# Binary convolution and wavelet block on one core: two packed pairs, six x slots, and a new order on SyncE, ScalarE and VectorE

## The chip, the cores and the metric

The kernel runs on one core of a Trainium2 chip. The metric is the device time of one execution in microseconds. Before the change it is 590.9 us, the median of 3 runs (589.91 to 591.27).

## The reference

The input x is 32 images of 64 channels and 56 x 56 pixels, float32. Two blocks follow each other:

```python
# block 0: three binary 3x3 convolutions of one binary activation
out = sign(x + bias0)
s = conv3x3(out, sw0) + conv3x3(shift4(out, 1), sw1) + conv3x3(shift4(out, 3), sw2)   # sw = mean|w| * sign(w)
x = prelu(bn(s) + x + bias1) + bias2
# block 1: Haar wavelet, two attentions, projection, inverse wavelet, residual
fused = relu(bn1(conv1x1(haar_dwt(x), fusion_w, fusion_b)))
sp = sigmoid(conv7x7([mean over channels, max over channels])) * fused
ch = sigmoid(mlp(mean over pixels of sp) + mlp(max over pixels of sp))
proj = relu(bn2(conv1x1(ch * sp, proj_w, proj_b)))                                     # 4 x 64 channels
out = haar_idwt(proj) + x
```

shift4 rolls one quarter of the channels down, one up, one right and one left, by 1 or by 3 pixels.

## The kernel before, in words

The 32 images are worked on as 16 pairs. 128 partitions hold 64 channels of the upper and of the lower half of an image; two images lie side by side in a slot of `xin`, of which there are five (SLOTS).

The signs of the two images of a pair are packed into one fp16 number each, 1536 times one plus the other, so one convolution serves both images. ScalarE makes the signs (`signs`, L387, into `sgn`), and VectorE packs them (`pack`, L538, L553, into `pk`, rows with a margin of 3 columns). SyncE then builds three planes per pair by DMA, one for each shift v = 0, 1, 2; two pairs have planes at once (`pp`). `base_plane` (L246) copies pk four times into plane 0, whose second 64 partitions hold the same rows moved up by one. `column_shifts` (L264) copies two quarters of the channels, moved sideways, from pk into plane v. `row_shifts` (L277) copies the other two quarters from plane 0 once this has landed (L285). `upper` (L291) copies partitions 0 to 63 of plane v into 64 to 127 once all eight copies have landed (L296).

TensorE convolves in six steps j of a pair (`conv`, L761), two for each plane. ScalarE rounds the result to one image's part (`quotients`, L401, into `qb`), TensorE subtracts it (`correct`, L784), and VectorE adds the one part from PSUM (`add_a`, L628) and the other from qb (`add_b`, L640) to x in place. Each step j of conv waits for the add_a two steps earlier, since PSUM holds two steps.

Then follow, one to three pairs later, `negative` (ScalarE, L446) and `prelu` (VectorE, L652), the fusion on TensorE (L834), transposes, the reductions over channels (L661) and pixels (L682), the two attentions, the projection (L888), `bands` (ScalarE, L414), and the inverse wavelet: `first_stage` on GpSimd (L357) for two bands and on VectorE (L690) for the other two, `second_stage` on VectorE (L704) into `res`, `add_identity` on GpSimd (L369), and `store` (L300). `res` has one tile for each image of a pair; second_stage waits until the store of the pair before has landed (L713).

Every engine has one queue, worked in the order in which the program writes it: the loops at L326 (SyncE), L378 (GpSimd), L500 (ScalarE), L728 (VectorE) and L906 (TensorE). A wait in a queue holds all that is behind it. The waits that the change touches are these:

```python
dve.wait_ge(s_roll[q][v - 1], 128 * ((pair - 1) // 2) + 128)   # L548, pack: copies of the pair before
act.wait_ge(s_pk, 3 * pair)                                    # L397, signs: pack of the pair before
sp.wait_ge(s_st[im], 32 * (pair - SLOTS) + 32)                 # L238, load: stores of the slot's last pair
sp.wait_ge(s_pk, 3 * pair + 3)                                 # L251, base_plane: this pair's pack
```

All DMAs are issued by SyncE, 28 for each pair: 2 loads, 4 of the base plane, 8 column copies, 8 row copies, 2 uppers and 4 stores.

## Time and profile before

| | |
|---|---|
| median of 3 runs | 590.9 us (589.91 to 591.27) |
| the profiled execution | 593.01 us |
| its span, first to last instruction | 591.2 us |
| mean granted TensorE clock | 0.892 |
| TensorE busy (matmul) | 441.7 us, 75% |
| VectorE busy | 465.1 us, 79% |
| ScalarE busy | 299.5 us, 51% |
| GpSimd busy | 233.9 us, 40% |
| DMA queue of SyncE | 96.18 MB, 74.5% of 16 engines' span |

The span is the stretch that the instructions of the trace cover; the execution's own time has 1.8 us around it. A busy share is an average over the start, the steady stretch and the tail, so the rows below are read by stretch. An operation's row gives the idle time of its engine ahead of it and what ended that. A DMA's row in SyncE's queue gives the time of its issue; when its data has landed is told by the view of the DMA issues or by the wait that it ends.

### The profile page before, as it was taken

Reading aid. Unit: us, or ns where it says so; the run is one execution under the profiler, and the core shown is the slowest. Engines: PE = TensorE matmul, PEld = TensorE weight load, DVE = VectorE, ACT = ScalarE, POOL = GpSimd, SP = SyncE. Lnnn points to the kernel's source line nnn. Section 1 sums busy time; section 2 is a strip of 40 time slices with the busy share of each in tenths; the row PEclk is TensorE's granted clock in tenths of the full one; section 3 lists DMA queues with packets and bytes.
Section 4 is the critical chain, followed back from the end, with each engine's and each line's share of the span. In section 5 each row is a group of like instructions: output and inputs, shape, how many; then the busy total and the mean of one; then the engine's idle time right before and its main releaser. Section 6 shows DMA issues by size and latency. Waiting matters only on the chain. (4 is left out here: it accounts for less than half of the span.)

```text
span 591.2 us, 10538 instructions
## 1 busy us (share of the span) xinstructions
PE 441.7 (75%) x4320; PEld 256.3 (43%) x4320; DVE 465.1 (79%) x423; ACT 299.5 (51%) x358; POOL 233.9 (40%) x77
## 2 busy tenths in 40 slices
PE   0557689898887969787786969688887969795540
PEld 0324354555453535454353535445453635452310
DVE  1527686989796989969696989949996979989545
ACT  4132556656653656465564646446664546362430
POOL 4000000262552627344362627333552827362562
PEclk9978999989996999889898999869997989896655
DMA  8858887878777887878878888978778888560343
GB/s 232 183 108 184 157 177 154 167 177 184 161 174 154 207 170 207 165 170 178 164 186 159 203 171 208 174 175 180 165 168 161 200 171 208 83 140 16 94 109 109
DMA packets 26832, 96.85 MB, mean 164 GB/s; under 512 B 8616, under 2 KB 9008, under 8 KB 26784
## 3 DMA queue, kind: packets, MB, share of 16 engines
q1 hardware_dynamic: 26784, 96.18, 74.5%
q8 instruction: 34, 0.56, 0.4%
q14 instruction: 14, 0.11, 0.1%
HBM read 27.82 MB, written 25.69 MB: 91 GB/s over the span
## 5 line engine op out<-in xcount | busy, mean ns | idle before, releaser
L779 PE MATMUL cv<-planes,wl 128*64 128x385 f16 (+1 forms) x2304 | 226.0, 351 | 66.4 <-DMA planes<-planes 36.5
L375 POOL TENSOR_TENSOR res<-res,xin 128x1568 f32<-128x1568 f32 x31 | 129.8, 4189 | 240.9 <-DVE res L714 240.9
L779 PEld LDWEIGHTS cv<-planes,wl 128*64 128x64 f16 x2304 | 152.3, 115 | 127.0 <-issue 44.2
L365 POOL TENSOR_TENSOR half<-band 128x784 f32<-128x784 f32 x32 | 98.3, 3092 | 107.1 <-ACT band L421 107.1
L411 ACT ACTIVATE qb<-cv 128x784 f16<-128x784 f32 x96 | 77.4, 818 | 78.1 <-PE cv L779 78.1
L636 DVE SCALAR_TENSOR_TENSOR xin<-cv,scale,xin 128x784 f32<-128x784 f32 x96 | 96.6, 1029 | 21.6 <-PE cv L790 21.1
L647 DVE SCALAR_TENSOR_TENSOR xin<-qb,bscale,xin 128x1568 f32<-128x1568 f16 x48 | 98.9, 2060 | 0.0
L553 DVE SCALAR_TENSOR_TENSOR pk<-sgn 128x84 f16<-128x84 f16 (+1 forms) x48 | 34.6, 796 | 71.3 <-DMA planes<-planes 66.6
L398 ACT ACTIVATE sgn<-xin,pr 128x1568 f16<-128x1568 f32 x32 | 49.6, 1595 | 65.9 <-DMA xin<-in_x 60.6
L714 DVE SCALAR_TENSOR_TENSOR res<-half,obias 128x784 f32<-128x784 f32 x64 | 82.5, 1297 | 0.1
L847 PE MATMUL lb<-xin,wf 64*64 64x392 f32 x512 | 65.6, 664 | 16.8 <-DVE xin L658 16.8
L421 ACT ACTIVATE band<-lb,bias,inv 128x784 f32<-128x784 f32 x64 | 62.6, 1002 | 17.5 <-PE lb L900 16.9
L458 ACT ACTIVATE neg<-xin,nkbias 128x1568 f32<-128x1568 f32 x32 | 51.3, 1603 | 34.2 <-DVE xin L658 22.5
L658 DVE SCALAR_TENSOR_TENSOR xin<-neg,calpha,xin 128x1568 f32<-128x1568 f32 x32 | 58.9, 1841 | 3.5 <-ACT neg L458 3.5
L900 PE MATMUL lb<-spa,wps 64*64 64x392 f32 x512 | 57.2, 545 | 2.8 <-ACT wps L493 1.6
L790 PE MATMUL cv<-qb,npack 128*128 128x392 f16 x192 | 48.5, 334 | 5.3 <-ACT qb L411 5.3
L700 DVE TENSOR_TENSOR half<-band 128x784 f32<-128x784 f32 x32 | 38.6, 1212 | 9.2 <-ACT band L421 9.2
L847 PEld LDWEIGHTS lb<-xin,wf 64*64 64x64 f32 x512 | 22.7, 170 | 52.5 <-issue 29.2
L821 PE MATMUL lb<-ident,spt 112*128 112x112 f32 x96 | 16.8, 287 | 34.0 <-DVE spt L680 34.0
L669 DVE TENSOR_REDUCE spin<-spt 112x14 f32<-112x896 f32 x32 | 33.3, 1085 | 4.2 <-ACT spt L443 4.2
L790 PEld LDWEIGHTS cv<-qb,npack 128*128 128x128 bf16 x192 | 13.2, 97 | 35.8 <-issue 19.7
L821 PEld LDWEIGHTS lb<-ident,spt 112*128 112x128 f32 x96 | 11.4, 162 | 39.7 <-DVE spt L680 39.7
(77 smaller groups left out, 243.0 us busy)
## 6 DMA issues: line engine op xcount, KB each, us to landing
out<-res SPq DMA_DIRECT2D x64, 392.0 KB, 5.0
xin<-in_x SPq DMA_DIRECT2D x30, 784.0 KB, 8.3
planes<-pk SPq DMA_DIRECT2D x64, 217.0 KB, 4.3
planes<-planes SPq DMA_DIRECT2D x32, 434.0 KB, 4.4
planes<-pk SPq DMA_DIRECT2D x128, 54.1 KB, 4.3
planes<-planes SPq DMA_DIRECT2D x32, 106.6 KB, 2.7
planes<-planes SPq DMA_DIRECT2D x32, 102.7 KB, 9.0
xin<-in_x SPq DMA_DIRECT2D x4, 392.0 KB, 6.2
```

The costliest lines, as they stand in the source:

```text
L365: nc.gpsimd.tensor_tensor(to, band[:, :, 0, :].rearrange(rows, w=W2), band[:, :, 1, :].rearrange(rows, w=W2), (ALU.add, ALU.subtract)[k]). ...
L375: nc.gpsimd.tensor_tensor(res[:, im, :], res[:, im, :], xin[:, l % SLOTS, im, :], ALU.add) \
L411: nc.scalar.activation(qb[:, 2 * j:2 * j + 2, :], cv[:, t:t + 2, 0:TN], ACT.Copy, scale=STEP / PACK).then_inc(s_q, 1)
L421: nc.scalar.activation(band[:, :, b, :], both(PROJ_BANK[b]), ACT.Relu, bias=bias2[:, b:b + 1], scale=inv2[:, b:b + 1]).then_inc(s_band, 1)
L636: nc.vector.scalar_tensor_tensor(out=duo_rows(p, j).rearrange("p (a b) -> p a b", b=TN), in0=cv[:, t:t + 2, 0:TN], scalar=scale[:, v:v + 1 ...
L647: nc.vector.scalar_tensor_tensor(out=xin[:, p % SLOTS, 1, :], in0=qb[:, v * TILES:(v + 1) * TILES, :].rearrange("p a b -> p (a b)"), scala ...
L658: nc.vector.scalar_tensor_tensor(out=x, in0=neg[:, :], scalar=calpha[:, 0:1], in1=x, op0=ALU.mult, op1=ALU.add).then_inc(s_z, 1)
L714: nc.vector.scalar_tensor_tensor(out=res[:, im, :].rearrange("p (q b) -> p q b", b=2)[:, :, dx], in0=half[:, im, 0, :], scalar=obias[:, 0: ...
L779: one = nc.tensor.matmul(cv[f * C:(f + 1) * C, t, 0:TN].rearrange("p (r w) -> p r w", w=W)[:, :, a:b], wl[:, v, k, :], pl[:, row:row + TR, ...
L790: one = nc.tensor.matmul(cv[:, j % DUOS * 2 + i, 0:TN], npack[:, :], qb[:, 2 * j + i, :], start=False, stop=True, skip_group_check=True)
L847: one = nc.tensor.matmul(lb[im * C:(im + 1) * C, FAR + f, 0:Q].rearrange("p (r w) -> p r w", w=W2), wf[f * C:(f + 1) * C, tap, :], src[f * ...
L900: one = nc.tensor.matmul(lb[f * C:(f + 1) * C, PROJ_BANK[b] + im, 0:Q], wps[im * C:(im + 1) * C, b, :], spa[im * C:(im + 1) * C, f, :], st ...
```

## The change

`pk` gets two halves, one for each parity of the pair, and `pack` waits for the copies of the pair two before. `xin` gets a sixth slot. SyncE's loop issues all copies of shifts 1 and 2 of one pair together, with the stores of the pair four before between them, then both uppers, the load and the base plane of the next pair. ScalarE's loop is written from another starting point; against the order before, `spatial_map` stands behind quotients(p+1, 0), the first `signs` ahead of `channel_sums`, and the second one between `hidden` and `channel_map`. VectorE's loop also starts elsewhere; the second `prelu` stands ahead of second_stage(·, 0, 0), and `pack` behind add_b(p, 0). TensorE's and GpSimd's loops stay as they are.

```diff
--- before.py
+++ after.py
@@ -69,7 +69,7 @@
 K7 = 7
 ORDER = (1, 0)
 
-SLOTS = 5
+SLOTS = 6
 PROJ_BANK = (0, 0, 2, 0)
 NEAR, FAR = 0, 2
 SMALL = 400
@@ -101,7 +101,7 @@
         xin = sb("xin", [P, SLOTS, 2, HP])
         planes = sb("planes", [P, 2, VAR, ROWS * RS], F16)
         sgn = sb("sgn", [P, 2, HP], F16)
-        pk = sb("pk", [P, HH * RS], F16)
+        pk = sb("pk", [P, 2, HH * RS], F16)
         qb = sb("qb", [P, VAR * TILES, TN], F16)
         fused = sb("fused", [P, 2, Q])
         spin = sb("spin", [GP, 2, NI])
@@ -252,7 +252,7 @@
                 if pair >= 2:
                     sp.wait_ge(s_conv, STEPS * (pair - 2) + DUOS)
                 for f in range(2):
-                    src = pk[f * C:(f + 1) * C, :]
+                    src = pk[f * C:(f + 1) * C, pp, :]
                     sp.dma_start(planes[0:C, pp, 0, (1 + f * HH) * RS:(1 + (f + 1) * HH) * RS], src).then_inc(s_e0[pp], 16)
                     sp.dma_start(planes[C:P, pp, 0, f * HH * RS:(f + 1) * HH * RS], src).then_inc(s_e0[pp], 16)
 
@@ -271,7 +271,7 @@
                     for f in range(2):
                         to = (1 + f * HH) * RS + X0
                         sp.dma_start(planes[g * GROUP:(g + 1) * GROUP, pp, v, to:to + RUN],
-                                     pk[f * C + g * GROUP:f * C + (g + 1) * GROUP, of:of + RUN]) \
+                                     pk[f * C + g * GROUP:f * C + (g + 1) * GROUP, pp, of:of + RUN]) \
                           .then_inc(s_roll[pp][v - 1], 16)
 
             def row_shifts(pair, v):
@@ -318,27 +318,24 @@
             sp.dma_start(w1[:, :, :], ca1).then_inc(s_par, 16)
             sp.dma_start(w2[:, :], ca2).then_inc(s_par, 16)
             base_plane(0)
-            column_shifts(0, 1)
             load(1)
-            row_shifts(0, 1)
-            upper(0, 1)
-
-            for p in range(PAIRS + 3):
+
+            for p in range(PAIRS + 4):
                 column_shifts(p, 2)
+                store(p - 4, 0)
+                column_shifts(p, 1)
+                row_shifts(p, 1)
                 row_shifts(p, 2)
+                store(p - 4, 1)
+                upper(p, 1)
                 upper(p, 2)
                 if p == 0:
                     sp.dma_start(toep[:, :, :], band7).then_inc(s_toep, 16)
-                store(p - 3, 0)
-                base_plane(p + 1)
-                store(p - 3, 1)
-                column_shifts(p + 1, 1)
-                row_shifts(p + 1, 1)
                 if live(p + 2):
                     if p + 2 == SLOTS - 1:
                         sp.wait_ge(s_set, 6)
                     load(p + 2)
-                upper(p + 1, 1)
+                base_plane(p + 1)
             for im in range(2):
                 sp.wait_ge(s_st[im], 32 * PAIRS)
 
@@ -346,7 +343,7 @@
         @block.gpsimd
         def _(pool):
             nc.gpsimd.memset(rnd[:, :], 1.0).then_inc(s_zero, 1)
-            nc.gpsimd.memset(pk[:, :], 0.0).then_inc(s_zero, 1)
+            nc.gpsimd.memset(pk[:, :, :], 0.0).then_inc(s_zero, 1)
             for pp in range(2):
                 border = planes[:, pp, :, :].rearrange("p v (r c) -> p v r c", c=RS)
                 nc.gpsimd.memset(border[:, :, 0:1, :], 0.0).then_inc(s_zero, 1)
@@ -498,31 +495,31 @@
             act.wait_ge(s_pr, 16)
 
             for p in range(-2, PAIRS + 3):
+                hidden(p - 2)
+                signs(p + 1, 1)
+                channel_map(p - 2)
+                fuse(p - 1)
+                quotients(p, 2)
+                quotients(p, 3)
+                bands(p - 2, 0)
+                keep_pixels(p - 1)
+                bands(p - 2, 1)
+                quotients(p, 4)
+                quotients(p, 5)
+                bands(p - 2, 2)
                 bands(p - 2, 3)
                 negative(p, 0)
-                spatial_map(p - 1)
                 if p == -1:
                     act.wait_ge(s_w, 16)
                     nc.scalar.activation(wl[:, :, :, :].rearrange("p a b c -> p (a b c)"), wstage, ACT.Sign).then_inc(s_wl, 1)
                     act.wait_ge(s_set, 3)
                     nc.scalar.activation(tmp[:, 6:12], tmp[:, 0:6], ACT.Sqrt).then_inc(s_sqrt, 1)
                 quotients(p + 1, 0)
+                spatial_map(p - 1)
                 negative(p, 1)
                 quotients(p + 1, 1)
+                signs(p + 2, 0)
                 channel_sums(p - 1)
-                signs(p + 2, 0)
-                signs(p + 2, 1)
-                hidden(p - 1)
-                channel_map(p - 1)
-                fuse(p)
-                quotients(p + 1, 2)
-                quotients(p + 1, 3)
-                bands(p - 1, 0)
-                keep_pixels(p)
-                bands(p - 1, 1)
-                quotients(p + 1, 4)
-                quotients(p + 1, 5)
-                bands(p - 1, 2)
 
 
         @block.vector
@@ -539,15 +536,15 @@
 
                 if not live(pair):
                     return
+                pp = pair % 2
                 if pair == 0:
                     dve.wait_ge(s_zero, 2 + 8)
-                else:
-                    q = (pair - 1) % 2
-                    dve.wait_ge(s_e0[q], 64 * ((pair - 1) // 2) + 64)
+                if pair >= 2:
+                    dve.wait_ge(s_e0[pp], 64 * (pair // 2))
                     for v in (1, 2):
-                        dve.wait_ge(s_roll[q][v - 1], 128 * ((pair - 1) // 2) + 128)
+                        dve.wait_ge(s_roll[pp][v - 1], 128 * (pair // 2))
                 dve.wait_ge(s_sgn, 2 * pair + 2)
-                dst = pk[:, :].rearrange("p (r c) -> p r c", c=RS)
+                dst = pk[:, pp, :].rearrange("p (r c) -> p r c", c=RS)
                 src = sgn[:, :, :].rearrange("p i (r w) -> p i r w", w=W)
                 for to, of, n in ((X0, 0, W), (0, W - HALO, HALO), (X0 + W, 0, HALO)):
                     nc.vector.scalar_tensor_tensor(out=dst[:, :, to:to + n], in0=src[:, 1, :, of:of + n], scalar=PACK,
@@ -725,18 +722,24 @@
             parameters()
             weights()
 
-            for p in range(-1, PAIRS + 3):
+            for p in range(0, PAIRS + 4):
+                first_stage(p - 3, 1)
+                weight_pixels(p - 2)
+                prelu(p - 1, 1)
+                second_stage(p - 3, 0, 0)
+                second_stage(p - 3, 0, 1)
+                channel_maxima(p - 2)
+                add_a(p, 0)
                 add_a(p, 1)
                 second_stage(p - 3, 1, 0)
-                if p >= 0:
-                    pack(p + 1)
+                add_b(p, 0)
+                pack(p + 1)
                 second_stage(p - 3, 1, 1)
                 if p - 3 == PAIRS - 1:
                     last_identity(p - 3)
-                add_b(p, 0)
                 add_a(p, 2)
                 add_a(p, 3)
-                if p == 0:
+                if p == 1:
                     mean_filter()
                 over_channels(p - 1)
                 add_b(p, 1)
@@ -747,13 +750,6 @@
                     fusion_bias()
                 first_stage(p - 2, 0)
                 prelu(p, 0)
-                first_stage(p - 2, 1)
-                weight_pixels(p - 1)
-                second_stage(p - 2, 0, 0)
-                prelu(p, 1)
-                second_stage(p - 2, 0, 1)
-                channel_maxima(p - 1)
-                add_a(p + 1, 0)
 
 
         @block.tensor
```

## Rows read from the trace of the kernel before

**Rows 1.** Busy by stretch: length, then PE, PEld, DVE, ACT, POOL, clock, DMA.

```profile
122.61:488.38 365.77, 299.45 (x2999) 176.45 (x3000) 309.02 (x264) 202.28 (x245) 167.30 (x44) 0.92 0.82 178
289.20:322.43 33.23, 26.83 (x282) 15.85 (x276) 27.74 (x24) 18.33 (x22) 16.41 (x4) 0.96 0.81 178
512.90:541.95 29.05, 22.29 (x221) 12.39 (x217) 26.12 (x22) 13.81 (x18) 13.83 (x5) 0.85 0.38 80
488.38:591.20 102.82, 62.88 (x571) 33.74 (x567) 78.77 (x61) 41.07 (x55) 51.75 (x16) 0.75 0.46 109
```

**Rows 2.** Waits of stretch 122.61 to 488.38: engine, line, releaser: us, times, longest.

```profile
DVE pk L553 <- DMA planes<-planes: 42.5, 11, 5.8
...
PE cv L779 <- DMA planes<-planes: 28.2, 11, 4.2
```

**Rows 3.** VectorE in order of time, typical period: start, us, line [idle before].

```profile
289.20 2.16 DVE L553 SCALAR_TENSOR_TENSOR pk<-sgn 128x1568 f16<-128x1568 f16 x3 [4.90 <-DMA planes<-planes]
291.22 1.03 DVE L714 SCALAR_TENSOR_TENSOR res<-half,obias 128x784 f32<-128x784 f32 x1
292.17 1.85 DVE L647 SCALAR_TENSOR_TENSOR xin<-qb,bscale,xin 128x1568 f32<-128x1568 f16 x1
...
316.02 1.77 DVE L714 SCALAR_TENSOR_TENSOR res<-half,obias 128x784 f32<-128x784 f32 x1
```

**Rows 4.** SyncE's queue, the same period: start, us of issuing, line, operation.

```profile
291.82 1.82 SPq L256 DMA_DIRECT2D planes<-pk  x1
...
297.43 1.34 SPq L307 DMA_DIRECT2D out<-res  x2
298.81 4.87 SPq L273 DMA_DIRECT2D planes<-pk  x4
303.78 2.43 SPq L288 DMA_DIRECT2D planes<-planes  x4
...
308.08 0.53 SPq L297 DMA_DIRECT2D planes<-planes  x1
...
311.23 2.43 SPq L288 DMA_DIRECT2D planes<-planes  x4
```

**Rows 5.** SyncE's queue in order of time, a pair without stores.

```profile
97.70 0.49 SPq L256 DMA_DIRECT2D planes<-pk  x1
...
100.46 3.16 SPq L273 DMA_DIRECT2D planes<-pk  x4
```

**Rows 6.** DMA issues of one period: operands, count, KB each, median us to landing.

```profile
out<-res SPq DMA_DIRECT2D x4, 392.0 KB, 5.6
...
planes<-planes SPq DMA_DIRECT2D x3, 434.0 KB, 4.0
```

**Rows 7.** TensorE in order of time: pair 0, the typical period, the last pair.

```profile
37.14 5.85 PE L779 MATMUL cv<-planes,wl 128*64 128x392 f16 x48 [6.69 <-DMA planes<-planes]
...
319.06 2.92 PE L779 MATMUL cv<-planes,wl 128*64 128x392 f16 x24 [3.39 <-DMA planes<-planes]
...
515.92 2.21 PE L779 MATMUL cv<-planes,wl 128*64 128x392 f16 x24
```

**Rows 8.** VectorE in order of time: the first two packs and the last pair.

```profile
12.79 2.16 DVE L553 SCALAR_TENSOR_TENSOR pk<-sgn 128x1568 f16<-128x1568 f16 x3 [4.71 <-ACT sgn L398]
...
41.48 2.16 DVE L553 SCALAR_TENSOR_TENSOR pk<-sgn 128x1568 f16<-128x1568 f16 x3 [10.77 <-DMA planes<-planes]
...
522.11 2.13 DVE L636 SCALAR_TENSOR_TENSOR xin<-cv,scale,xin 128x784 f32<-128x784 f32 x2 [2.87 <-PE cv L790]
...
526.14 2.50 DVE L647 SCALAR_TENSOR_TENSOR xin<-qb,bscale,xin 128x1568 f32<-128x1568 f16 x1
```

**Rows 9.** GpSimd in order of time: the last memset, and an identity add.

```profile
5.71 0.96 POOL L355 MEMSET planes<- 128x495 f16 x1
...
313.41 3.54 POOL L375 TENSOR_TENSOR res<-res,xin 128x1568 f32<-128x1568 f32 x1 [8.22 <-DVE res L714]
```

## The prediction

> **What bounds the kernel now.** I read four views in turn. First the busy times by stretch: between the fifth pair's pack at 122.61 and the last one's at 488.38 lie 11 periods of 365.77 / 11 = 33.25 us [rows 1]. One typical period of 33.23 us holds 27.74 us of VectorE, 26.83 of TensorE, 18.33 of ScalarE, 16.41 of GpSimd, and the 16 DMA engines are busy 0.81 of it, 26.9 us. Nothing is full, so a ring of waits sets the period. Second, the waits name it: `pack` (L553) waited 42.5 us in these 11 periods for plane copies, 3.9 a period, and the third conv step (j = 2) waited 28.2 us for its plane, 2.6 a period [rows 2]. Third, VectorE in order of time: pack runs at 289.20 after 4.90 us of idleness and everything of the pair stands behind it on that engine [rows 3]. Fourth, SyncE's queue closes the ring: after pack it issues the base plane (291.82), a store, the column copies of shift 1 (298.81), its row copies (303.78), a load, `upper` of v=1 (308.08), column and row copies of v=2 (the last by 313.66); only when those have landed may the single `pk` be overwritten [rows 4]. With one pk the ring is pack, 22 us of issuing, some 9 of landing, pack: 33 us.
>
> **The change, part by part.** Times below count from the end of a pack (J), where SyncE begins the base plane.
>
> *Two pk.* pack now waits for copies of two pairs ago, over since a period. The 4.90 us go. What is late next has three candidates, and the period is the largest.
>
> (a) VectorE's own work: 27.74 us a period [rows 1]. With less idleness more of it meets GpSimd: an add_b (L647) took 1.85 us in the typical period and 2.50 beside GpSimd's first stage in the last one [rows 3, 8]; two such add_b at half that surcharge each add 0.65. So 28.4; bounds 27.7 (none) and 29.0 (both whole). The last pair's round, which had no pack, agrees: 26.12 us of VectorE [rows 1] and pack's 2.16 are 28.3. The moves of `pack` behind add_b(p,0) and of the second prelu ahead of second_stage add no work; sgn stays single, which only keeps signs behind the pack of the pair before, a period earlier. In ScalarE's order signs(p+2,0) is now ahead of channel_sums and may hold it for its length, under 2 us; channel_maxima stands behind a prelu and two second_stage on VectorE, which cover it; if ScalarE came later by more, VectorE would wait for the rest.
>
> (b) The store ring, which is new. The second store of an iteration, store(p-4,1), moves behind 16 small copies. second_stage(l,1,0) needs the image's store of the pair before it landed (there are two res tiles), and behind it on VectorE stand add_b and pack: 1.03 + 1.85 + 2.16 = 5.0 us [rows 3]. So the period is at least the store's landing after J plus 5.0. Issues ahead of it: base four, columns of v=2, two stores, columns of v=1, row copies of v=1 and v=2, and the first half of the store. SyncE issues more slowly while a store is in flight: the base took 291.82 to 297.43 = 5.61 us then, and 97.70 to 100.46 = 2.76 us in the pair without stores; four column copies 4.87 against 3.16 [rows 4, 5]. In the new order no store is in flight at J, but one is at columns v=1. So 2.76 + 3.16 + 1.34 + 4.87 + 2.43 + 2.43 + 0.67 = 17.7, and landing 5.6 after that issue [rows 6]: 23.3, period 28.3. Lower end with 2.43 for every four: 2.76 + 4 x 2.43 + 2.0 = 14.5, landing 20.1, period 25.1, which (a) hides. Upper end with 4.87 for every four and 5.61 for the base: 27.1 + 5.6 = 32.7, period 37.7. I take the middle, since its stores lie where the slow row's did. The first store, store(p-4,0), is issued by about J+7 and lands by J+13; its second_stage comes after some 17 us of VectorE's work, so it is covered by 4.
>
> (c) The plane ring. `upper` of v=1 is issued behind that second store, at J+18.4 (17.7 + 0.67). It takes 4.0 us with little ahead of it [rows 6], and 319.06 - 308.08 = 11.0 behind a load of 1568 KB [rows 4, 7]. Behind a store of 784 KB I put it half-way, 7.5: landed at J+25.9; ends J+22.4 and J+29.4. From the start of conv j=2 to the start of its add_a (j=2) it is 522.11 - 515.92 = 6.2 us [rows 7, 8]. pack of the next pair stands ahead of that add_a now, so the ring closes over two periods: 25.9 + 6.2 + (27.74 - 1.03) = 58.8, or 29.4 each. Ends 27.7 and 31.2.
>
> So the new period is 29.4 us, by (c), with (a) and (b) about a microsecond behind.
>
> *Planes together in the queue.* 28 DMAs and the same bytes remain, so DMA's 26.9 us a period fit under 29.4 at 91%. The load now precedes the base plane. It waits for the store of the same iteration (about 5 us before the next J) and its 1568 KB sit in front of the base. A base DMA, with half of an upper's bytes, lands within upper's 4.0 us [rows 6], so by J+6.8 (2.76 + 4.0); behind a load by the 7.0 more that upper took there, less the 5 us of start: 2 us, J+8.8. The row copies that wait for it are due at 2.76 + 3.16 + 1.34 + 4.87 = J+12.1. Cost 0; if the load starts 2 us later, 2 us on (b) and (c) each.
>
> *Six slots.* Slot p-4 is released by a store of the same iteration, as slot p-3 was. signs(p+2,0) comes some 17 us after J and the load has landed by then, so ScalarE's wait for x goes; it was not on VectorE's path, so it gives nothing by itself. The memset of pk doubles; today all memsets end at 6.67 and pack(0) waits for signs until 12.79, 6.1 us of cover [rows 8, 9]: nothing, and had it none, less than a microsecond or two, once.
>
> *The start.* conv j=2 of pair 0 waited 6.69 us for its plane and pack(1) 10.77 for copies [rows 7, 8]. pack(1) goes ahead by some 7, but the base of pair 1 waits behind the uppers and load(2), and conv j=2 is helped little as its upper now stands behind eight more issues (5 us) but not behind a blocked VectorE. Up to the pack at 122.61 I expect 6 us gained; ends 0 and 10. *The tail* after 488.38 (102.82 us) keeps its order; 2.87 us of VectorE's idleness there [rows 8] is where pack's moved neighbours save at most 1.5; ends 0 and 3.
>
> **Sum.** 11 x (33.25 - 29.4) = 42.4, plus 6, plus 1.5: 49.9 us. The span goes from 591.2 to 541.3. The profiled execution took 593.0 (1.8 around the span), 2.1 above the median of 590.9; taken off the median, 541.0.
>
> **A rule weighed.** VectorE's second_stage took 1.77 us where GpSimd's add (313.41, 3.54 us) was running, and 1.03 elsewhere [rows 3, 9]; the add_b at 292.17 stayed at 1.85. The Trainium skill (SBUF — State Buffer, "Who interferes with whom") says that VectorE with two SBUF inputs and GpSimd reading SBUF exclude each other for the whole instruction, the later one waiting. The 1.77 agrees; many of VectorE's operations overlapped GpSimd at no cost, so the trace shows it only in part. If it held for every overlap, the rival "port" below is the result.
>
> **The rivals.**
> *Queue-bound (faster, by less).* (b) or (c) at the late side: upper behind a full backlog, 31.2 us a period: 11 x 2.05 + 6 = 28.6, 562 us. For it: DMA at 91% leaves little slack, and 11.0 us of landing has happened each period. Against: that was behind twice the bytes.
> *Port.* GpSimd's identity add, 3.54 us, stops VectorE once a period: 27.74 + 3.54 = 31.3; 11 x 1.95 + 7.5 = 29, so 562 as well. For it 1.77 against 1.03, against it the add_b that did not stretch.
> *VectorE alone.* (b) and (c) early, 27.74 + 0.3: 11 x 5.2 + 9 = 66, 525 us.
> *Store ring, slower.* second_stage waits for a store issued behind 22 DMAs. At the upper end of (b), 37.7 a period: 11 x 4.45 - 6 = 43 us lost, 634. It decides from a landing later than 33.25 - 5.0 = J+28.2. For it: slow issues held for all of the 14 us after a store; against: only one of the groups ahead of it follows a store.
> *Nothing gained:* late at J+28, about 590.
>
> **How the numbers follow.** Forecast case (period 28.4 to 30.4, so 552 to 530) 0.57; queue-bound 0.18; port 0.05; VectorE alone 0.08; store ring slower 0.09; nothing gained 0.03. Range 525 to 573: below it lies about 0.05, above it the slower cases and the tail of queue-bound, about 0.15. About 0.2% (1.2 us) is what a measurement of this kernel can tell from no change. Faster 0.57 + 0.18 + 0.05 + 0.08 = 0.88, same 0.03, slower 0.09.
>
> **What would show it.** Right: no wait of pack on copies; VectorE above 27 us in a period of about 29; a short wait of conv j=2 on plane copies as the main one left. Wrong by (b): VectorE idle before second_stage (L714), released by a DMA of `out`. Wrong by the port: L714 and L647 at above 2.5 us on the mean. Wrong in the queue: row copies (L288) of SyncE waiting for the base plane. My sum fails above all if issues stay slow without a store in flight, since every slow group of four adds 2.4 us to (b) whole and to (c) by half.

## The result, and the profile after

The changed kernel takes 555.68 us (median of 4 runs, 553.67 to 557.59) where the kernel before, run beside it, takes 590.7: a ratio of 0.9393, 95% interval 0.9363 to 0.9424. It is faster by 35.0 us; 49.9 were forecast. The time lies within the range given, and outside the 530 to 552 us of the forecast case. The profiled execution took 556.87 us with a span of 555.1.

The same three stretches as before [rows 1] tell where the gain lies. The start, up to the pack of the fifth pair, ends at 119.98 instead of 122.61: 2.6 us (6 forecast). The 11 periods take 333.08 us instead of 365.77, 30.28 each instead of 33.25: 32.7 us (42.4 forecast with 29.4). The tail takes 102.04 us instead of 102.82: 0.8 (1.5 forecast). Of the 13.8 us of span that are missing, 9.7 are in the periods.

Busy time by stretch, columns as in [rows 1]; the first five lines are the 11 periods and four single ones, the last three are the three groups of 24 matmuls shown further below:

```profile
119.98:453.06 333.08, 282.72 (x2931) 170.25 (x2928) 303.78 (x266) 200.18 (x241) 146.59 (x44) 0.95 0.86 191
206.89:240.85 33.96, 31.46 (x311) 19.04 (x309) 28.15 (x25) 19.71 (x25) 12.28 (x4) 0.90 0.94 212
240.85:268.89 28.04, 21.49 (x237) 13.09 (x233) 27.56 (x25) 16.89 (x20) 14.18 (x4) 0.99 0.78 166
300.98:329.29 28.31, 23.17 (x241) 13.52 (x237) 26.87 (x26) 17.53 (x20) 14.20 (x4) 0.94 0.85 183
329.29:363.31 34.02, 31.52 (x313) 18.90 (x309) 28.18 (x26) 19.74 (x25) 12.30 (x4) 0.90 0.94 214
...
297.45:299.66 2.21, 2.21 (x28) 1.33 (x25) 2.21 (x3) 1.67 (x2) 1.01 (x1) 1.00 0.86 182
328.77:331.78 3.01, 3.01 (x25) 1.57 (x25) 3.01 (x5) 0.00 (x0) 0.00 (x0) 0.71 0.94 221
332.65:336.78 4.13, 4.13 (x29) 2.01 (x30) 0.00 (x0) 2.29 (x4) 3.27 (x1) 0.50 1.01 217
```

The periods are not equal: from 206.89 on they run 33.96, 28.04, 32.09, 28.31, 34.02, 29.12, 32.27, 28.36. In the short one of 28.04 us VectorE is busy 27.56, so it is full; the longest have the same VectorE work and about 6 us of idleness. That is a ring that closes over two periods. The waits of these 11 periods (engine, line, releaser: us in all, times, longest), to be read against [rows 2], have lost pack's 42.5 us, while `add_a` (L633) now waits 23.9 us for TensorE (9.0 before, at L636):

```profile
PE cv L775 <- DMA planes<-planes: 24.7, 7, 5.3
DVE xin L633 <- PE cv L786: 23.9, 11, 5.8
DVE res L711 <- DMA out<-res: 5.1, 6, 1.7
```

VectorE in order of time (start, us, line, idle time ahead of it), from one pack to the next but one:

```profile
300.98 2.15 DVE L550 SCALAR_TENSOR_TENSOR pk<-sgn 128x1568 f16<-128x1568 f16 x3
...
326.57 1.03 DVE L711 SCALAR_TENSOR_TENSOR res<-half,obias 128x784 f32<-128x784 f32 x1 [0.94 <-DMA out<-res]
327.52 1.84 DVE L644 SCALAR_TENSOR_TENSOR xin<-qb,bscale,xin 128x1568 f32<-128x1568 f16 x1
329.29 2.15 DVE L550 SCALAR_TENSOR_TENSOR pk<-sgn 128x1568 f16<-128x1568 f16 x3
...
338.11 2.13 DVE L633 SCALAR_TENSOR_TENSOR xin<-cv,scale,xin 128x784 f32<-128x784 f32 x2 [5.78 <-PE cv L786]
...
363.31 2.15 DVE L550 SCALAR_TENSOR_TENSOR pk<-sgn 128x1568 f16<-128x1568 f16 x3
```

The steps j = 2 and j = 3 of conv on TensorE. 297.45 is j = 2 of the pair ahead, which had no wait; 328.77 and 332.65 are j = 2 and j = 3 of the pair whose planes are made from the pack at 300.98:

```profile
297.45 2.21 PE L775 MATMUL cv<-planes,wl 128*64 128x392 f16 x24
...
328.77 3.01 PE L775 MATMUL cv<-planes,wl 128*64 128x392 f16 x24 [3.25 <-DMA planes<-planes]
...
332.65 4.13 PE L775 MATMUL cv<-planes,wl 128*64 128x392 f16 x24
```

And SyncE's queue after the pack at 300.98, the counterpart of [rows 4, 5]:

```profile
303.15 0.51 SPq L256 DMA_DIRECT2D planes<-pk  x1
...
305.96 3.29 SPq L273 DMA_DIRECT2D planes<-pk  x4
309.29 2.05 SPq L307 DMA_DIRECT2D out<-res  x2
311.38 4.22 SPq L273 DMA_DIRECT2D planes<-pk  x4
315.71 5.16 SPq L288 DMA_DIRECT2D planes<-planes  x8
320.92 1.22 SPq L307 DMA_DIRECT2D out<-res  x2
322.19 2.92 SPq L297 DMA_DIRECT2D planes<-planes  x2
326.56 2.63 SPq L240 DMA_DIRECT2D xin<-in_x  x2
```

Here J, the end of the pack, is 300.98 + 2.15 = 303.13. The two-period ring is read off these three views: `upper` of v=1 has landed when conv j=2 starts at 328.77, J + 25.6; from there to its add_a 9.34 us (338.11 - 328.77); from there to the end of the next but one pack 363.31 + 2.15 - 338.11 = 27.35 us. The sum is 62.3 us, the length of the two periods (28.31 + 34.02).

The same ring closes five times running, from the end of the pack at 119.98 to that of the pack at 424.70. The landing came at J + 25.0 to J + 26.5, and from add_a to the end of the pack it was 27.3 us each time. What varied was conv j=2 to its add_a: 6.18, 9.39, 7.79, 9.34 and 7.58 us, 8.06 on the mean. The rounds took 58.9 to 62.3 us, 60.9 on the mean; the one shown is the longest. In the first and the third, conv j=2 ran like this:

```profile
147.49 2.21 PE L775 MATMUL cv<-planes,wl 128*64 128x392 f16 x24 [2.95 <-DMA planes<-planes]
...
268.02 3.65 PE L775 MATMUL cv<-planes,wl 128*64 128x392 f16 x24 [3.87 <-DMA planes<-planes]
```

### The profile page after: what moved, and what is told of

Its sections match the earlier page's. It is cut to its first block and busy times, and to the rows that moved or that the text cites. A ratio compares the mean times of both kernels' runs of the same rounds, so it can differ in the third digit from the quotient of the medians.

```text
span 555.1 us, 10536 instructions
## 1 busy us (share of the span) xinstructions
PE 428.6 (77%) x4320; PEld 252.9 (46%) x4320; DVE 462.4 (83%) x423; ACT 298.3 (54%) x358; POOL 210.3 (38%) x77
## 5 line engine op out<-in xcount | busy, mean ns | idle before, releaser
L775 PE MATMUL cv<-planes,wl 128*64 128x385 f16 (+1 forms) x2304 | 224.5, 350 | 57.9 <-DMA planes<-planes 32.3
L372 POOL TENSOR_TENSOR res<-res,xin 128x1568 f32<-128x1568 f32 x31 | 110.2, 3555 | 220.6 <-DVE res L711 220.6
L633 DVE SCALAR_TENSOR_TENSOR xin<-cv,scale,xin 128x784 f32<-128x784 f32 x96 | 96.7, 1025 | 51.6 <-PE cv L786 51.1
L362 POOL TENSOR_TENSOR half<-band 128x784 f32<-128x784 f32 x32 | 92.8, 2921 | 114.7 <-ACT band L418 114.7
L644 DVE SCALAR_TENSOR_TENSOR xin<-qb,bscale,xin 128x1568 f32<-128x1568 f16 x48 | 100.0, 2084 | 0.0
L711 DVE SCALAR_TENSOR_TENSOR res<-half,obias 128x784 f32<-128x784 f32 x64 | 76.9, 1226 | 5.2 <-DMA out<-res 5.1
L455 ACT ACTIVATE neg<-xin,nkbias 128x1568 f32<-128x1568 f32 x32 | 51.3, 1602 | 30.8 <-DVE xin L655 18.9
L655 DVE SCALAR_TENSOR_TENSOR xin<-neg,calpha,xin 128x1568 f32<-128x1568 f32 x32 | 58.9, 1841 | 3.6 <-ACT neg L455 3.6
L896 PE MATMUL lb<-spa,wps 64*64 64x392 f32 x512 | 55.4, 527 | 3.3 <-ACT band L418 1.7
L843 PE MATMUL lb<-xin,wf 64*64 64x392 f32 x512 | 54.8, 569 | 3.2 <-DVE xin L655 3.1
L395 ACT ACTIVATE sgn<-xin,pr 128x1568 f16<-128x1568 f32 x32 | 50.9, 1597 | 7.7 <-DMA pr<-in_par 5.4
L843 PEld LDWEIGHTS lb<-xin,wf 64*64 64x64 f32 x512 | 20.0, 150 | 33.6 <-issue 23.5
L488 ACT ACTIVATE chmap<-lb 128x1 f32<-128x1 f32 x16 | 2.7, 171 | 51.9 <-PE lb L882 51.9
## 6 DMA issues: line engine op xcount, KB each, us to landing
planes<-planes SPq DMA_DIRECT2D x32, 102.7 KB, 2.7
```

The source lines that it names most:

```text
L362: nc.gpsimd.tensor_tensor(to, band[:, :, 0, :].rearrange(rows, w=W2), band[:, :, 1, :].rearrange(rows, w=W2), (ALU.add, ALU.subtract)[k]). ...
L372: nc.gpsimd.tensor_tensor(res[:, im, :], res[:, im, :], xin[:, l % SLOTS, im, :], ALU.add) \
L455: nc.scalar.activation(neg[:, :], xin[:, m % SLOTS, ORDER[i], :], ACT.Relu, bias=nkbias[:, 0:1], scale=-1.0).then_inc(s_neg, 1)
L633: nc.vector.scalar_tensor_tensor(out=duo_rows(p, j).rearrange("p (a b) -> p a b", b=TN), in0=cv[:, t:t + 2, 0:TN], scalar=scale[:, v:v + 1 ...
L644: nc.vector.scalar_tensor_tensor(out=xin[:, p % SLOTS, 1, :], in0=qb[:, v * TILES:(v + 1) * TILES, :].rearrange("p a b -> p (a b)"), scala ...
L655: nc.vector.scalar_tensor_tensor(out=x, in0=neg[:, :], scalar=calpha[:, 0:1], in1=x, op0=ALU.mult, op1=ALU.add).then_inc(s_z, 1)
```

## The experiments

Twelve kernels were run. Medians, the ratio to the kernel before in the same call, and the mean of the 11 periods from the fifth pack to the sixteenth in the profiled execution:

| | us | ratio (95%) | period |
|---|---|---|---|
| before | 590.7 | 1 | 33.25 |
| changed | 555.68 | 0.9393 (0.9363 to 0.9424) | 30.28 |
| e1 upper ahead of the second store | 553.11 | 0.9346 (0.9314 to 0.9379) | 30.06 |
| e2 a third res tile | 556.12 | 0.9411 (0.9357 to 0.9466) | 30.05 |
| e3 matmuls that fill the wait | 552.17 | 0.9354 (0.9300 to 0.9407) | 30.11 |
| e4 before, with two pk | 592.44 | 1.0014 (0.9991 to 1.0038) | 33.01 |
| e5 changed, with one pk | 558.2 | 0.9430 (0.9369 to 0.9491) | 30.24 |
| e6 = e1 + e2 | 544.81 | 0.9223 (0.9174 to 0.9272) | 29.45 |
| e7 = e1 + second_stage behind pack | 536.72 | 0.9088 (0.9052 to 0.9123) | 28.75 |
| e8 changed, ScalarE and VectorE as before | 548.53 | 0.9271 (0.9220 to 0.9323) | 29.50 |
| e9 changed, pack alone as before | 541.0 | 0.9135 (0.9099 to 0.9171) | 28.92 |
| e10 = e1 + pack right behind add_a | 537.3 | 0.9073 (0.9037 to 0.9109) | 28.83 |
| e11 = e10 + base plane ahead of the load | 534.42 | 0.9020 (0.8985 to 0.9054) | 28.60 |
| e12 = e9 with ScalarE as before | 538.56 | 0.9074 (0.8999 to 0.9149) | 29.17 |

### The plane ring and the store ring

**e1: the upper copy of v=1 ahead of the second store.**

```diff
-                store(p - 4, 1)
                 upper(p, 1)
+                store(p - 4, 1)
                 upper(p, 2)
```

> SyncE issues upper(p,1) ahead of store(p-4,1). Theory, plane ring: in the changed kernel upper of v=1 lands 25.6 us after J, conv j=2 of every other pair waits 3.3 us for it, runs at the lower clock and reaches add_a 9.3 us later, so two periods take about 60.6. Here upper lands near J+21.7 and that wait goes. If nothing else binds the period is VectorE's 28.4: about 535 us. Rival, store ring: the second store now lands at J+24.5 to J+25.5, and second_stage, add_b and pack behind it make 29.5 to 30.5 a period: 547 to 556, with idle time of VectorE before second_stage of 1 to 2 us a period. Rival, VectorE and GpSimd are full: no change, 555.

553.11 us. The alternation is gone: the eleven periods lie between 29.3 and 30.8. TensorE's wait for plane copies falls from 32.3 us of the whole span to 11.1, and VectorE waits for stores 27.4 us instead of 5.1. Waits of the whole span:

```profile
DVE xin L633 <- PE cv L786: 29.7, 18, 9.5
DVE res L711 <- DMA out<-res: 27.4, 12, 3.5
```

So the long and short periods were the plane ring, and the store ring stands right behind it: taking the one away alone gains 2.6 us of median, near what the runs scatter.

**e2: a third tile of res**, so that the second_stage ahead of pack waits for a store of two pairs ago.

```diff
-        res = sb("res", [P, 2, HP])
+        res = sb("res", [P, 3, HP])
+        def rt(l, im):
+            return 2 if im == ORDER[0] else l % 2
...
-                if dx == 0 and l:
-                    dve.wait_ge(s_st[im], 32 * l)
+                if dx == 0 and l > i:
+                    dve.wait_ge(s_st[im], 32 * (l - i))
```

> A third res tile, so that second_stage(l,1,0) waits for the store of two pairs ago. Plane ring: store waits were 5.1 us in all in the changed kernel, so 551 to 556. Store ring as the bound: the period falls to 28.4, 535.

556.12 us, and the periods alternate as in the changed kernel (28.03 and 31 to 33). The store waits are gone and the time is the same: the store ring is not what ends last while the plane ring stands.

**e6: both together.**

```diff
-                store(p - 4, 1)
                 upper(p, 1)
+                store(p - 4, 1)
...
-        res = sb("res", [P, 2, HP])
+        res = sb("res", [P, 3, HP])
```

> upper(p,1) ahead of store(p-4,1), and a third res tile. Theory, the plane ring and the store ring are the two bounds, each hidden by the other so far: with both away VectorE's 27.6 us and some 0.7 of waits make 28.3 a period: 530 to 540. Rival, a third bound lies just below (DMA busy 26 us of 30, or the base plane behind the load): 29.3 a period, 544 to 550.

544.81 us, 10.9 below the changed kernel: two rings of nearly one length give their time back only when both go. A third then shows, conv j=0 waiting for the base plane that SyncE issues behind the load. Waits of the whole span; 20.9 of the 41.4 us are the first pair's:

```profile
PE cv L778 <- DMA planes<-pk: 41.4, 10, 20.9
DVE xin L636 <- PE cv L789: 24.4, 18, 10.3
```

### The clock behind the wait

**e3: 32 matmuls ahead of the wait of conv j=2**, in even pairs from the fifth on; their result is overwritten. TensorE then does not stand still while the plane copy lands.

```diff
+                if j >= DUOS or p:
+                    pe.wait_ge(s_accA, STEPS * p + j - DUOS + 1)
...
                 elif j % DUOS == 0:
+                    if j == DUOS and p % 2 == 0 and p >= 4:
+                        for r in range(FILL):
+                            for f in range(2):
+                                nc.tensor.matmul(cv[f * C:(f + 1) * C, 0, 0:TN].rearrange("p (r w) -> p r w", w=W),
+                                                 wl[:, 0, 1, :], plane(pp, 0)[:, r:r + TR, X0:X0 + W],
+                                                 start=True, stop=True)
                     pe.wait_ge(s_dup[pp][v - 1], 16 * (p // 2) + 16)
-                if j >= DUOS or p:
-                    pe.wait_ge(s_accA, STEPS * p + j - DUOS + 1)
```

> In even pairs from 4 on, 32 small matmuls into PSUM columns that conv j=2 overwrites, ahead of its wait for the plane (work added, result unchanged). Clock theory: conv j=2 and j=3 then run at 2.21 us each where they took 3.0 and 4.1, the six slow periods of 31 to 34 us lose 2 to 3 each: 538 to 545. Rival, the clock is not what delays add_a: 555 or, by the added matmuls, up to 560.

552.17 us, less of a gain than the theory's 538 to 545. TensorE in order of time (L771 are the added matmuls, L782 is conv): a filled pair, and a pair without them:

```profile
323.67 2.94 PE L771 MATMUL cv<-planes,wl 128*64 128x392 f16 x32 [0.49 <-DVE xin L634]
326.58 2.21 PE L782 MATMUL cv<-planes,wl 128*64 128x392 f16 x24
329.25 2.21 PE L782 MATMUL cv<-planes,wl 128*64 128x392 f16 x24
...
356.03 4.13 PE L782 MATMUL cv<-planes,wl 128*64 128x392 f16 x24 [2.84 <-DMA planes<-planes]
361.03 4.13 PE L782 MATMUL cv<-planes,wl 128*64 128x392 f16 x24
```

In the filled pair conv runs at the upper level of the clock (granted 1.00), and its add_a (332.76) comes 6.18 us after the start at 326.58 instead of 9.34. The ring there is 25.7 + 6.18 + 27.3 = 59.2 us, and the two periods from 298.71 to 357.94 take just that. But the wait moved: the next pair, which has no filler, stood 2.84 us and ran at half clock (granted 0.50), and its period took 33.84. So the clock's part of the ring is shown: 9.34 - 6.18 = 3.2 us of two periods in the round shown above, 8.06 - 6.18 = 1.9 on the mean of the five. Fillers in every other pair get back 3.5 us of median, and the interval overlaps the changed kernel's.

### The single pk

**e4: the kernel before with nothing but two pk** and pack's wait on the copies two pairs before.

```diff
-        pk = sb("pk", [P, HH * RS], F16)
+        pk = sb("pk", [P, 2, HH * RS], F16)
...
-                else:
-                    q = (pair - 1) % 2
-                    dve.wait_ge(s_e0[q], 64 * ((pair - 1) // 2) + 64)
+                if pair >= 2:
+                    dve.wait_ge(s_e0[pp], 64 * (pair // 2))
```

> The kernel before with two pk and nothing else. Plane ring: upper of v=1 stays behind the load and lands at J+28.5, two periods are 28.5 + 9.3 + 26.7 = 64.5, 32.3 each: about 577. Rival, the single pk was the whole ring and the queue order is worth nothing: about 555.

592.44 us, ratio 1.0014 (0.9991 to 1.0038): no gain at all, and neither theory had that. Pack no longer waits for copies, yet it stands for 50.0 us, now for the signs, and these for x. Waits of the whole span, of ScalarE, VectorE and SyncE:

```profile
ACT sgn L398 <- DMA xin<-in_x: 76.0, 16, 7.5
...
DVE pk L553 <- ACT sgn L398: 50.0, 15, 4.9
...
SPq L297 <- DMA planes<-planes: 135.0, 32, 9.6
```

In SyncE's queue in order of time, L297 is `upper`, L273 and L288 are the column and row copies:

```profile
304.58 1.38 SPq L240 DMA_DIRECT2D xin<-in_x  x2
306.34 0.53 SPq L297 DMA_DIRECT2D planes<-planes  x1
306.91 2.49 SPq L273 DMA_DIRECT2D planes<-pk  x4
309.49 2.43 SPq L288 DMA_DIRECT2D planes<-planes  x4
321.54 0.52 SPq L297 DMA_DIRECT2D planes<-planes  x1
...
324.35 1.85 SPq L256 DMA_DIRECT2D planes<-pk  x1
```

The last copies of v=2 are issued by 311.92, behind a load of x, and `upper` of v=2 (L297, the second) waits for them until 321.54, 9.6 us; the store and the next base plane (324.35, the one before was at 290.02) stand behind it. The kernel before had the same wait of SyncE, 134.7 us in all. From the fifth pack to the sixteenth SyncE waits 93.8 us for plane copies in e4 and 103.8 in the kernel before, some 9 us a period, about 6 for TensorE, and in neither kernel once for pack. So SyncE's queue closes the ring by itself, without pack; pack's wait for the copies was one of two things that ended at that time. In the changed kernel it is the other way round: SyncE waits 56.2 us for pack in these periods and not once for plane copies, and the row copies of v=2 (102.7 KB each) land 2.7 us after their issue at the median, where they took 9.0 before.

**e5: the changed kernel with one pk**, e4's edit the other way round.

```diff
-        pk = sb("pk", [P, 2, HH * RS], F16)
+        pk = sb("pk", [P, HH * RS], F16)
...
-                if pair >= 2:
-                    dve.wait_ge(s_e0[pp], 64 * (pair // 2))
+                else:
+                    q = (pair - 1) % 2
+                    dve.wait_ge(s_e0[q], 64 * ((pair - 1) // 2) + 64)
```

> The changed kernel with a single pk, pack waiting for the copies of the pair before. Theory, SyncE's order is what broke the old ring: all copies of a pair have landed by about J+20 and the next pack comes at J+26 or later, so pack never waits: 553 to 558. Rival, the second pk carries the gain: pack waits again by microseconds a period, above 570.

558.2 us, the changed kernel's time within the intervals; pack waited for copies once, 3.1 us. With the copies of a pair issued together they are over before the next pack. The second pk is worth nothing that these runs can tell, in either order.

### The order of VectorE and ScalarE

**e8: the changed kernel with the whole loops of ScalarE and VectorE of the kernel before.** On VectorE this is, written from the changed loop's start (ScalarE's part stands at e12):

```diff
+                second_stage(p - 3, 0, 0)
                 prelu(p - 1, 1)
-                second_stage(p - 3, 0, 0)
                 second_stage(p - 3, 0, 1)
...
-                add_b(p, 0)
                 pack(p + 1)
                 second_stage(p - 3, 1, 1)
+                add_b(p, 0)
```

> The changed kernel with the loops of ScalarE and VectorE from the kernel before: only pk, the slots and SyncE's order differ from before. Theory: neither order is on the plane ring, 552 to 559. Rival, the new orders carry part of the gain (both signs behind channel_sums again, pack ahead of add_b again): 562 or more.

548.53 us: 7 us faster than the changed kernel, its periods between 28.7 and 30.2 instead of 28 and 34. Both theories missed. SyncE's order, with the pk and the slots, is thus worth 42 us, and the new engine orders together cost 7. By e5 the second pk has no part in it that can be told; the slots and the order were not run apart.

**e9: only pack ahead of add_b(p, 0) again.**

```diff
                 second_stage(p - 3, 1, 0)
-                add_b(p, 0)
                 pack(p + 1)
                 second_stage(p - 3, 1, 1)
                 if p - 3 == PAIRS - 1:
                     last_identity(p - 3)
+                add_b(p, 0)
```

> The changed kernel with one edit undone: pack ahead of add_b(p,0) on VectorE again. Theory: pack's place is on both rings, 1.85 us of add_b fewer on each; the two-period ring loses 1.85 and the wait of conv j=2 mostly goes, so that TensorE stays at the higher clock: 546 to 551, the gain that the run with both old loops showed. Rival, ScalarE's order or the second prelu carried that gain: 554 to 557.

541.0 us, 14.7 below the changed kernel, more than was expected. TensorE, then VectorE, in order of time:

```profile
321.78 2.21 PE L775 MATMUL cv<-planes,wl 128*64 128x392 f16 x24 [2.61 <-DMA planes<-planes]
...
324.46 2.21 PE L775 MATMUL cv<-planes,wl 128*64 128x392 f16 x24
```

```profile
323.99 1.84 DVE L644 SCALAR_TENSOR_TENSOR xin<-qb,bscale,xin 128x1568 f32<-128x1568 f16 x1
327.97 2.13 DVE L633 SCALAR_TENSOR_TENSOR xin<-cv,scale,xin 128x784 f32<-128x784 f32 x2 [2.14 <-PE cv L786]
```

The move gives twice. Add_b's 1.84 us leave the ring, and lie in VectorE's former wait. And TensorE's wait is 2.61 us, after which the 24 matmuls take 2.21: from conv j=2 to its add_a it is 6.19 us, not 9.34. The ring's sum becomes 62.3 - 1.84 - 3.15 = 57.3, or 28.7 a period; the 11 periods took 28.92 on the mean, and 11 x (30.28 - 28.92) = 15.0 is the gain. The length of the wait is not what kept the clock up, since conv took 2.21 us here behind a wait of 3.24 too:

```profile
379.86 2.21 PE L775 MATMUL cv<-planes,wl 128*64 128x392 f16 x24 [3.24 <-DMA planes<-planes]
```

**e12: e9 with ScalarE's loop of the kernel before**, which stands between e9 and e8. Written from the changed loop's start:

```diff
                 hidden(p - 2)
-                signs(p + 1, 1)
                 channel_map(p - 2)
...
+                spatial_map(p - 1)
                 quotients(p + 1, 0)
-                spatial_map(p - 1)
                 negative(p, 1)
                 quotients(p + 1, 1)
-                signs(p + 2, 0)
                 channel_sums(p - 1)
+                signs(p + 2, 0)
+                signs(p + 2, 1)
```

> The kernel with only pack moved back ahead of add_b(p, 0) took 541.0 us, the one with the whole ScalarE and VectorE loops of the kernel before 548.5. Between them stand ScalarE's order and the place of the second prelu. Here pack is ahead of add_b, VectorE is else as in the changed kernel, and ScalarE's loop alone is that of the kernel before (spatial_map, both signs and then hidden, where the changed kernel has one of the signs behind hidden). Theory, ScalarE's order has the 7.5 us: two signs of 1.6 us each stand ahead of hidden instead of one, hidden and the channel map come some 1.5 us later, and the projection and the inverse wavelet with them; about 548 us (546 to 551), periods of 28.9 to 30.2. Rival, the place of prelu has it: about 541 us (539 to 543), periods of 28.2 to 29.4 as with pack moved alone.

538.56 us (535.21 to 542.01), as e9 and 10 below e8: ScalarE's order is worth nothing here, and the place of the second prelu is what e8 lacked. The fusion's matmuls by line (busy us, mean ns of one | idle ahead), over the 11 periods, e8 and then e12:

```profile
L844 PE MATMUL lb<-xin,wf 64*64 64x392 f32 x352 | 54.5, 784 | 11.3 <-DVE xin L655 11.3
```

```profile
L843 PE MATMUL lb<-xin,wf 64*64 64x392 f32 x352 | 36.4, 553 | 2.0 <-DVE xin L655 2.0
```

With prelu one second_stage later TensorE stands 11.3 us for it instead of 2.0, and the same matmuls take 784 ns on the mean instead of 553; the granted clock of these periods is 0.91 against 0.97. That the short wait is what lowers the clock is the reading that fits, but no run changed the wait alone.

### Going on from there

**e7: e1, and both second_stage(p-3, 1, ·) behind pack**, so that pack stands behind no store.

```diff
                 add_a(p, 1)
-                second_stage(p - 3, 1, 0)
                 add_b(p, 0)
                 pack(p + 1)
+                second_stage(p - 3, 1, 0)
                 second_stage(p - 3, 1, 1)
```

> upper(p,1) ahead of store(p-4,1), and second_stage(p-3,1,0) behind pack on VectorE, so that no pack stands behind the wait for the store. Same theory: 530 to 541. Rival, the store still ends last for VectorE: 550 to 553, with idle time before second_stage of over 1 us a period.

536.72 us, as expected: both rings are shortened by order alone, without e2's tile.

**e10: e1, and pack right behind add_a(p, 1)**, then add_b and both second_stage.

```diff
                 add_a(p, 1)
-                second_stage(p - 3, 1, 0)
-                add_b(p, 0)
                 pack(p + 1)
+                add_b(p, 0)
+                second_stage(p - 3, 1, 0)
                 second_stage(p - 3, 1, 1)
```

> upper(p,1) ahead of store(p-4,1); on VectorE pack directly behind add_a(p,1), then add_b, then both second_stage. Theory: both rings are now several microseconds under VectorE's own 27.7: 528 to 537. Rival, pack now waits for the second signs, which stand behind hidden on ScalarE: 538 or more, with idle time of VectorE before pack released by signs.

537.3 us, the same as e7 and at the upper end of the theory. Pack is now so early that it waits for the signs, as the rival had it: 17.1 us in 16 waits.

**e11: e10, and the base plane ahead of the load.**

```diff
+                base_plane(p + 1)
                 if live(p + 2):
                     if p + 2 == SLOTS - 1:
                         sp.wait_ge(s_set, 6)
                     load(p + 2)
-                base_plane(p + 1)
```

> As the kernel with pack directly behind add_a(p,1), and base_plane(p+1) ahead of load(p+2). Theory: the last late transfer is the base plane behind the load (10 us or more of waits of conv j=0 in 10 periods): these waits go, 525 to 533. Rival, the load now stands in front of the column copies, uppers land later and conv j=2 waits again: 540 to 550.

534.42 us (three of the four runs 533.88 to 534.64, one 544.94), just above the theory's 533. It is the lowest median of all and 21.3 below the changed kernel, but its interval overlaps e10's. Waits of the whole span: the one for the base plane is the first pair's alone, and TensorE's steps and the signs share what is left.

```profile
DVE xin L633 <- PE cv L786: 22.1, 18, 8.7
PE cv L775 <- DMA planes<-pk: 21.1, 1, 21.1
DVE pk L550 <- ACT sgn L395: 19.6, 15, 4.5
```

Its periods lie between 27.9 and 29.7, near VectorE's own 27.4 (301.39 / 11).

## Why the prediction was right and wrong

| step | forecast | measured |
|---|---|---|
| pack's wait for copies goes | yes | yes: no such wait is left |
| (a) VectorE's own work | 28.4 (27.7 to 29.0) | 27.6 on the mean; short periods of 28.04, 27.56 of it busy |
| (b) second store landed | J + 23.3, period 28.3 | 326.57 = J + 23.4, period 28.31 |
| (c) upper of v=1 landed | J + 25.9 | J + 25.0 to J + 26.5, mean J + 25.6 |
| (c) conv j=2 to its add_a | 6.2 | 6.18 to 9.39, mean 8.06 |
| (c) add_a to the end of the pack | 26.71 | 27.3 |
| (c) two periods | 58.8 | 58.9 to 62.3, mean 60.9 |
| mean period | 29.4 | 30.28 |
| start, tail | 6 and 1.5 | 2.6 and 0.8 |

**The mechanism was right, one term mis-sized.** The plane ring over two periods sets the time, as (c) said, and its landing was forecast within 0.4 us of the mean. The step that failed is "From the start of conv j=2 to the start of its add_a (j=2) it is ... 6.2". I took it from the last pair [rows 7, 8], where conv j=2 started without a wait and took 2.21 us. The typical period of the kernel before said otherwise in the same group: after 3.39 us of waiting the same 24 matmuls took 2.92 us, and in the trace of before the next 24 took 4.13 and add_a came at 328.41, 9.35 us after 319.06. That is the 9.34 of the round shown. I counted on a wait of conv j=2 as the main one left, and took for the time behind it a row that had no wait. Not every round pays so much: the first of the five, with conv at 2.21 us behind a wait of 2.95, took 58.9 us against the forecast's 58.8. With the mean of 8.06 in place of 6.2 the sum reads 25.9 + 8.06 + 26.71 = 60.7, 30.3 a period, which is what was measured (30.28). By the same working that makes 590.9 - 11 x 2.92 - 7.5 = 551.3 us; the other 4.1 us are the start and the tail. The 9.35 taken alone would have given 558.7, too late by 3. e3 and e9, with conv at 2.21, had the forecast's 6.2 and sums of 59.2 and 57.3.

**"The moves of `pack` behind add_b(p,0) and of the second prelu ahead of second_stage add no work"** is true of VectorE's busy time and was the wrong question. For add_b what counts is on which side of pack it stands while the ring closes through pack: e9 shows that move to cost 14.7 us. The prelu stays on one side of pack; its move counts through TensorE, which waits 11.3 us for it in e8 and 2.0 in e12, and gives back about 10 us. How these waits add up to the 10 us was not taken apart. My price for both moves was zero.

**"With one pk the ring is pack, 22 us of issuing, some 9 of landing, pack"** named the right stretch of time and the wrong owner. In e4 a ring of the same length closes without the single pk, and its queue shows where: the wait of `upper` of v=2 holds the base plane of the next pair and the load behind it. "The 4.90 us go" failed where only pk was doubled, and in the changed kernel they go with one pk too (e5). That the sum came out near is luck in this step, since the new order removed SyncE's blocked wait, which the prediction did not name: SyncE's L297 waits for copies fell from 134.7 us to 7.2.

**"Six slots ... gives nothing by itself"** was not run alone. The new order can't do without it: with five, load(p+2) would wait for a store that SyncE issues an iteration later, behind that load. In the kernel before, and in e4, no load ever waits for its slot, so a sixth slot had nothing to free there. ScalarE's wait for x, which I took to be off the path, is what pack's wait ends with in e4; that x comes late because its load stands in SyncE's held queue fits, but no run moved the load alone.

**The start** gained 2.6 of 6. Pack(1) came at 32.32 instead of 41.48, 9 us earlier, but pack(2) only 3.3 (65.05 against 68.38): the add_a behind conv j=2 of the first pair stood 10.57 us for TensorE. I gave the start 6 us where its own sentence saw little help for conv j=2.

**The rivals.** The port rival would have given 31.3 in every period; short periods of 28.04 with VectorE busy 27.56 exclude it. Its marks did not come either: second_stage (L711) took 1.23 us on the mean and add_b (L644) 2.08. The Trainium skill (SBUF — State Buffer, "Who interferes with whom") has a VectorE instruction with two SBUF inputs contend with a GpSimd instruction that reads SBUF, for a pair of ports that only one of them holds at a time. The trace of after agrees in part: add_b took 2.51 us at 342.14 beside GpSimd's two first stages of 5.23 us together, and 1.83 at 307.81 beside two that took 7.16. "Store ring, slower" did not come, as the issues came at the speed that I took. "Queue-bound" had the right time for 62.3 (31.2 a period), but by a late landing, and the landing was on time.

## What to carry to other kernels

When a ring is summed from a trace, take every term from places where the same wait stands ahead of it, and from several; behind a wait of 3 to 5 us on TensorE the same work took 6.2 to 9.4 us, in the row without a wait 6.2. When an operation is moved on an engine that is not full, ask on which side of the ring's closing instruction it ends up, not what it costs in busy time. A wait that two queues share is not removed by freeing one: before paying for a buffer, see what else ends at the same moment, in the issuing queue above all.

## What the runs showed of the hardware

A wait of TensorE for a plane can cost twice. After 3.25 us of idleness TensorE ran the next 24 matmuls at a mean granted clock of 0.71 and the 24 after them at 0.50, which is 1.2 of 2.4 GHz: 3.01 and 4.13 us instead of 2.21 and 2.21. In e3, after 2.84 us, both groups took 4.13. But both took 2.21 after 2.95 us in the changed kernel and after 3.24 in e9, and after 5.34 us in the changed kernel only the first was slow (3.61, then 2.21). So the length of the wait alone does not decide. What does, these runs don't tell; that 2.7 us of conv hang on it, they do.
